# Down projection of a decoder layer in plain fp32, with activations as stationary operand and tokens on the result's partitions

## What was changed

The down projection no longer uses split operands. ScalarE copies the turned z once, as plain fp32, into a buffer of three slots; that block is the stationary operand (128x128, one for each of two token tiles) and the unsplit weights (128x68, plain fp32) move. The result has tokens on its partitions, both token tiles in one bank; VectorE reads it there, earlier in its order of work. VectorE's eight LO parts, ScalarE's copy of the result and the two transposes are gone, as is the splitting of the weights at the start.

```diff
             def x2_down(i, j):
                 pe.wait_ge(*freed(i, "x2t", j))
                 if j == 0:
                     free(i, "mid")
                 for dt in range(2):
-                    last = three(bank("mid")[0:ARW, 0:T], lambda p: ar[:, 2 * j + dt, p, :],
-                                 lambda p: t_part[:, j % 2, p, dt * T:(dt + 1) * T],
-                                 j == 0 and dt == 0, j == 7 and dt == 1)
+                    for t in range(CT_):
+                        o = (dt * CT_ + t) * P
+                        last = mm(bank("mid")[:, t * P:t * P + ARW], zt_buf[:, j % 3, o:o + P], ar[:, 2 * j + dt, :],
+                                  start=j == 0 and dt == 0 and t == 0, stop=j == 7 and dt == 1,
+                                  skip_group_check=True)
                 last.then_inc(mid_used if j < 7 else bank_full[bank_of("mid", 0)], 1)
...
-            def mid_transpose(i):
-                pe.wait_ge(*freed(i, "mid"))
-                free(i, "midt")
-                for t in range(CT_):
-                    last = nc.tensor.transpose(bank("midt")[:, t * P:t * P + ARW], midt[0:ARW, t * P:(t + 1) * P],
-                                               ident[0:ARW, 0:ARW])
-                last.then_inc(bank_full[bank_of("midt", 0)], 1)
...
-            def x2t_hi_parts(i, j):
+            def x2t_copy(i, j):
                 act.wait_ge(*full(i, "x2t", j))
-                if j >= 2:
-                    act.wait_ge(mid_used, (i - 1) * 7 + j - 1)
-                activation(t_part[:, j % 2, HI, :], bank("x2t", j)[:, :], ACT.Copy).then_inc(x2t_hi, 1)
+                if j >= 3:
+                    act.wait_ge(mid_used, (i - 1) * 7 + j - 2)
+                activation(zt_buf[:, j % 3, :], bank("x2t", j)[:, :],
+                           ACT.Copy).then_inc(bank_free[bank_of("x2t", j)], 1)
...
-            def mid_copies(i):
-                act.wait_ge(*full(i, "mid"))
-                activation(midt[0:ARW, :], bank("mid")[0:ARW, 0:T],
-                           ACT.Copy).then_inc(bank_free[bank_of("mid", 0)], 1)
...
             def late_split():
                 dve.wait_ge(late_loaded, 16 * 7)
-                v.tensor_reduce(row_sums[:], ar_staged.rearrange("p (n e) -> p e n", n=NT_), AX.X,
+                v.tensor_reduce(row_sums[:], ar[:].rearrange("p n e -> p e n"), AX.X,
                                 ALU.add).then_inc(a_summed, 1)
                 split(wq, w_staged, CT_, -1.0)
-                split(ar, ar_staged, NT_)
...
-            def x2t_lo_parts(i, j):
-                dve.wait_ge(x2t_hi, (i - 1) * 8 + j + 1)
-                v.tensor_tensor(t_part[:, j % 2, LO, :], bank("x2t", j)[:, :],
-                                t_part[:, j % 2, HI, :].bitcast(F32),
-                                ALU.subtract).then_inc(bank_free[bank_of("x2t", j)], 1)
...
             def mid_normed(i):
-                dve.wait_ge(*full(i, "midt"))
+                dve.wait_ge(*full(i, "mid"))
                 dve.wait_ge(mean_ready, (i - 1) * CT_ + CT_)
                 for t in range(CT_):
-                    last = v.scalar_tensor_tensor(md[:, t, :], bank("midt")[:, t * P:t * P + ARW], rstd[:, 1, t:t + 1],
+                    last = v.scalar_tensor_tensor(md[:, t, :], bank("mid")[:, t * P:t * P + ARW], rstd[:, 1, t:t + 1],
                                                   mean_part[:, t, :], ALU.mult, ALU.add)
...
                 if ffn:
                     ln_finish(i - 1, 1)
                     mid_means(i)
+                    mid_normed(i)
                 residual(i, 0)
```

More of the change, by code:

```diff
@@ L40, in bank_of @@
             "q": n % 3, "qt": 3 + n % 2, "y": 5 + 2 * (n % 2), "yt": 6,
-            "x2t": (7, 6, 4)[n % 3], "rowa": 3, "mid": 5, "midt": 3, "gated": 5, "delta": (2, 3, 2, 3, 6, 7, 5, 4)[n % 8]}[stage]
+            "x2t": (7, 6, 4)[n % 3], "rowa": 3, "mid": 5, "gated": 5, "delta": (2, 3, 2, 3, 6, 7, 5, 4)[n % 8]}[stage]
 def products(ffn, rest):
@@ L49, in products @@
     ffn_a = [("x2t", j, 0) for j in range(8)] + [("mid", 0, 0)] if ffn else []
-    midt = [("midt", 0, 0)] if ffn else [("rowa", 0, 0)]
+    rowa = [] if ffn else [("rowa", 0, 0)]
     ffn_b = [("gated", 0, 0)] if ffn else []
@@ L53, in products @@
     if not rest:
-        return ffn_a + midt + ffn_b + ffn_c
+        return ffn_a + ffn_b + ffn_c
     deltas = [ffn_c[:CH], ffn_c[CH:]]
@@ L60, in products @@
     out = [("qk", 0, 0)] + heads("k", 0, 4) + ffn_a + heads("av", 0, 2) + turned(0, 0, 1) + [("qk", 1, 0)]
-    out += midt + [("g", 0, 0)] + turned(0, 2, 3) + heads("k", 1, 4) + heads("mt", 0, 3) + ffn_b
+    out += rowa + [("g", 0, 0)] + turned(0, 2, 3) + heads("k", 1, 4) + heads("mt", 0, 3) + ffn_b
     out += heads("av", 1, 2) + turned(1, 0, 1) + deltas[0] + [("qk", 2, 0), ("g", 1, 0)] + turned(1, 2, 3)
@@ L118, in build @@
         wo = sb("wo", [P, OT_, T])
-        ar = sb("ar", [P, NT_, 2, ARW], F32R)
+        ar = sb("ar", [P, NT_, ARW])
         b2 = sb("b2", [P, D], F32R)
@@ L143, in build @@
         e_buf = sb("e_buf", [P, D])
+        zt_buf = sb("zt_buf", [P, 3, 512])
         t_part = sb("t_part", [P, 2, 2, 512], F32R)
@@ L152, in build @@
         row_sums = sb("row_sums", [P, ARW])
-        midt = ybuf[:, 0, :]
         md = sb("md", [P, CT_, ARW])
@@ L227, in build @@
         y_made, y_square, y_guard, y_r = sem("y_made"), sem("y_square"), sem("y_guard"), sem("y_r")
-        x2t_hi, mid_used = sem("x2t_hi"), sem("mid_used")
+        mid_used = sem("mid_used")
         gate_step, gate_diff, gate_exp = sem("gate_step"), sem("gate_diff"), sem("gate_exp")
@@ L251, in build @@
         w_staged = ybuf[:].rearrange("p a t -> p (a t)")
-        ar_staged = x2[:, 0, 0:NT_ * ARW]
         block = stack.enter_context(nc.Block())
@@ L281, in late_consts @@
                 sp.wait_ge(wk_ready, 1)
-                for dst, src in ((w_staged, wqt), (wv[:], wvt), (wo[:], wot), (ar_staged, art), (x2[:, 1, :], bt),
+                for dst, src in ((w_staged, wqt), (wv[:], wvt), (wo[:], wot), (ar[:].rearrange("p n e -> p (n e)"), art), (x2[:, 1, :], bt),
                                  (bo8[:], bo), (g16[:], g)):
@@ L587, in heads @@
                 turned_first(0)
-                if ffn:
-                    mid_transpose(i)
                 qk(i, 1)
@@ L819, in heads @@
                     for j in range(3):
-                        x2t_hi_parts(i, j)
+                        x2t_copy(i, j)
                 ct_split_hi(i, 0)
@@ L827, in heads @@
                     for j in range(5, 8):
-                        x2t_hi_parts(i, j)
+                        x2t_copy(i, j)
                 exp_keys(i, 0)
-                if ffn:
-                    mid_copies(i)
                 et_hi_parts(i, 0, 0)
@@ L1133, in mid_normed @@
             def mid_normed(i):
-                dve.wait_ge(*full(i, "midt"))
+                dve.wait_ge(*full(i, "mid"))
                 dve.wait_ge(mean_ready, (i - 1) * CT_ + CT_)
                 for t in range(CT_):
-                    last = v.scalar_tensor_tensor(md[:, t, :], bank("midt")[:, t * P:t * P + ARW], rstd[:, 1, t:t + 1],
+                    last = v.scalar_tensor_tensor(md[:, t, :], bank("mid")[:, t * P:t * P + ARW], rstd[:, 1, t:t + 1],
                                                   mean_part[:, t, :], ALU.mult, ALU.add)
-                last.then_inc(bank_free[bank_of("midt", 0)], 1)
+                last.then_inc(bank_free[bank_of("mid", 0)], 1)
             def key_min(i, h, c):
@@ L1224, in step @@
                     dve.wait_ge(gate_step, r * 8 + n[0])
-                dve.wait_ge(*freed(i, "midt"))
+                dve.wait_ge(*freed(i, "mid"))
                 logits = md[:, :, ER:ARW]
@@ L1375, in heads @@
                 if ffn:
-                    x2t_lo_parts(i, 0)
                     z_stats(i - 1, 3)
-                    x2t_lo_parts(i, 1)
                     ln_prepare(i - 1, 1)
[L1380 to L1392, removed]
+                for c in range(CH):
+                    key_min(i, 0, c)
                 if ffn:
@@ L1405, in heads @@
                 if ffn:
-                    mid_normed(i)
                     gates(i)
@@ L1511, in rest @@
             def rest(i):
-                x2t_lo_parts(i, 0)
                 z_stats(i - 1, 3)
                 ln_prepare(i - 1, 1)
-                for j in range(1, 8):
-                    x2t_lo_parts(i, j)
                 ln_finish(i - 1, 1)
```

## The computation

```python
x = _layernorm(x + attn(x, bv_q, bv_k, bv_v))
x = _layernorm(x + xattn(x, ctx, ctx, Wq, Wk, Wv, Wo, bo, g))
x = _layernorm(x + ffn(x, router_w, A, B))

def ffn(x, router_w, A, B):           # E = 4 experts, R = 16, D = 2048
    logits = flat @ router_w.T
    topk_vals, topk_idx = jax.lax.top_k(logits, 2)
    gates = softmax(logits with all but the top two at -inf)
    mid = jnp.einsum('tf,erf->ter', flat, A)
    all_deltas = jnp.einsum('ter,eor->teo', mid, B) * 4.0
    return jnp.einsum('te,teo->to', gates, all_deltas)
```

## Baseline

| | |
|---|---|
| time before, median of 3 runs | 2469.44 us (2469.1 to 2470.16) |
| time of the profiled execution | 2470.6 us |
| its span | 2468.9 us |
| TensorE matmul busy | 2392.3 us, 97% |
| VectorE busy | 1898.4 us, 77% |
| ScalarE busy | 1492.2 us, 60% |
| GpSimd busy | 1025.6 us, 42% |
| mean granted TensorE clock | 0.989 of full speed |

### Profiler output for the unedited kernel

The page is one execution under the profiler, slowest core; times in us unless marked ns, Lnnn a source line. Parts: engine busy times, 40 slices in busy tenths (PEclk is TensorE's granted clock), DMA queues, the critical chain, the costliest instruction groups (busy, mean ns, idle before and its releaser), DMA issues.

```text
span 2468.9 us, 49956 instructions
## 1 busy us (share of the span) xinstructions
PE 2392.3 (97%) x15300; PEld 2078.1 (84%) x15300; DVE 1898.4 (77%) x4446; ACT 1492.2 (60%) x4754; POOL 1025.6 (42%) x833
## 2 busy tenths in 40 slices
PE   3999999999999999999999999999999999999995
PEld 3898888988888888898888889888898988889884
DVE  6677777877777877878877778777778778778776
ACT  2383764838557484674837658485674847648373
POOL 5063351624526163361624517154361533616241
PEclk8999999999999999999999999999999999999998
DMA  5112131202212111122111212012122121311100
GB/s 207 44 35 69 70 103 70 76 29 87 86 70 95 60 53 69 70 95 78 47 58 73 100 70 87 35 70 86 70 95 77 36 69 70 101 72 68 36 36 35
DMA packets 51404, 176.33 MB, mean 71 GB/s; under 512 B 5024, under 2 KB 5152, under 8 KB 46752
## 3 DMA queue, kind: packets, MB, share of 16 engines
q1 hardware_dynamic: 51104, 172.70, 19.7%
HBM read 139.13 MB, written 33.55 MB: 70 GB/s over the span
## 4 chain that ended last, share of the span: by engine, by line
PE 65%; issue 14%; POOL 12%; ACT 5%; DVE 3%; DMA 0%; POOLq 0%; ACTq 0%; SPq 0%; DVEq 0%
PE bank L354 13%; PE bank L356 13%; PE bank L355 13%; PE bank L365 7%; PE bank L376 7%; POOL e_buf L971 5%; PE bank L398 3%; POOL c_part L960 2%; PE bank L492 2%; PE bank L446 2%; POOL c_part L936 2%; ACT e_buf L690 2%; PE bank L548 2%; POOL yr L976 2%; PE bank L518 1%
## 5 line engine op out<-in xcount | busy, mean ns | idle before, releaser
L756 ACT ACTIVATE e_buf<-bank,qmin 128x64 f32<-128x64 f32 x1024 | 309.6, 325 | 147.4 <-DVE e_buf L1290 146.1
L971 POOL TENSOR_TENSOR e_buf<-e_buf,qrden 128x512 f32<-128x512 f32 x256 | 268.2, 1050 | 225.4 <-DVE qrden L1305 219.6
L354 PE MATMUL bank<-ct_part,t_part 128*128 128x256 f32 x1024 | 308.8, 302 | 21.5 <-DVE t_part L1163 20.4
L354 PE MATMUL bank<-m_part,t_part 128*128 128x256 f32 x1024 | 311.4, 304 | 4.6 <-DVE t_part L1314 1.7
L355 PE MATMUL bank<-ct_part,t_part 128*128 128x256 f32 x1024 | 289.9, 283 | 0.0
L356 PE MATMUL bank<-ct_part,t_part 128*128 128x256 f32 x1024 | 289.7, 283 | 0.0
L355 PE MATMUL bank<-m_part,t_part 128*128 128x256 f32 x1024 | 289.0, 282 | 0.0
L356 PE MATMUL bank<-m_part,t_part 128*128 128x256 f32 x1024 | 288.7, 282 | 0.0
L1163 DVE TENSOR_TENSOR t_part<-bank,t_part 128x512 fp32r<-128x512 f32 x256 | 173.5, 689 | 122.0 <-ACT t_part L701 118.3
L966 POOL TENSOR_TENSOR rstd<-ve,minus_half 128x2 f32<-128x2 f32 x48 | 33.1, 689 | 562.9 <-DVE ve L1204 560.3
L701 ACT ACTIVATE t_part<-bank 128x512 fp32r<-128x512 f32 x256 | 149.6, 597 | 161.8 <-PE bank L356 136.2
(11 more groups left out here) (153 smaller groups left out, 7091.1 us busy)
## 6 DMA issues: line engine op xcount, KB each, us to landing
xt_buf<-in_xt SPq DMA_DIRECT2D x64, 512.0 KB, 5.7
raw<-in_ctx SPq DMA_DIRECT2D x64, 512.0 KB, 4.8
xa<-in_x SPq DMA_DIRECT2D x64, 512.0 KB, 4.9
raw<-in_ctxt SPq DMA_DIRECT2D x64, 512.0 KB, 3.4
out<-x SPq DMA_DIRECT2D x32, 1024.0 KB, 4.1
vb<-in_bv_v SPq DMA_DIRECT2D x1, 1024.0 KB, 7.1
x<-in_bt SPq DMA_DIRECT2D x1, 1024.0 KB, 9.2
x<-in_art SPq DMA_DIRECT2D x1, 544.0 KB, 9.2
```

Source lines behind the costliest of these rows:

```text
L354: mm(dst, stat(HI), mov(HI), start=first, stop=False)
L756: one = activation(e_buf[:, o + h * LD:o + (h + 1) * LD], bank("q", s)[:, h * LD:(h + 1) * LD], ACT.Exp, bias=qmin[:, s % 2, h:h + 1], sca ...
L971: tt(v, v, qrden[:, n % 2, :].unsqueeze(2).to_broadcast([P, LH, LD]), ALU.mult).then_inc(q_norm, 1)
```

## Expected

The prediction took TensorE, 97% busy, to bound the kernel. Its terms, 27.6 for the products - 3 - 2 - 3, summed to about +19 us, giving 2488 us with a range of 2472 to 2497.

## On the chip

The kernel now needs 0.75% more time.

| | before | after |
|---|---|---|
| time, median | 2469.61 us (4 runs, 2469.1 to 2470.16) | 2487.07 us (4 runs, 2486.36 to 2491.82) |
| ratio | | 1.0075, 95% interval 1.0057 to 1.0092 |
| span of the profiled execution | 2468.9 us | 2485.4 us |

A forecast was written before the change was run, and what follows sets the result against it.

The forecast's parts named there:

- the pace of a half: Down projection in the loop: each half of a plain fp32 product takes 0.115 us, adding 27.6 us over 15 sequences.
- the transposes left out: Loop of the down projection: dropping two transposes gives back about 0.22 us a sequence, 3 us together.
- The weights not split at the start: Kernel start: TensorE's one long wait gets shorter by the 2.0 us of the split that falls away.
- The last sequence alone: Last sequence, waiting for VectorE and ScalarE: an estimated 3 us less for the LO step, copy and transposes.
- The rival of the prediction: Down projection: halves start about 0.07 us apart, a j costs 0.56 us, total 2445 us; chance of faster 0.11.

## Looking back

### Why the prediction came out right, and which terms were mis-sized

The prediction was 2488 us, slower; measured were 2487.07. It read that TensorE, 97% busy, sets the time, and that plain fp32 products with 68 moving columns would be paced by the load of their 128-column stationary block. That step is right and is the main cause of the measured outcome. But two errors of other steps partly cancelled: the products were priced 8.7 us too high, and a loss of about 6 us on VectorE was not foreseen. That the sum came within 1 us is luck.

**Main cause: eight weight loads of 128 columns replace six fp32r products.** Before, the 68 weight columns were stationary, 256 tokens moved, and six matmuls started 0.115 us apart. Now the tokens are stationary, each plain fp32 product is executed as two halves, and eight halves with a 128-column load each start 0.106 us apart on average, though only 68 columns move. A step j of the down projection went from 1.13 to 1.29 us, the eight steps of a pass cost 1.26 us more, and 15 passes 18.9 us. With the moving columns widened from 68 to 128 the kernel took 2488.94 us, 1.9 more than the changed kernel: these moving columns do not set the pace. With the stationary block cut to 64 columns (half of the tokens left out) the halves started 0.067 us apart, their loads 0.059, and the kernel took 2471.7 us: the loaded columns do. That run had been expected at 2443 us; 0.15 us a block were lost where its narrow loads meet the transposes.

The Trainium skill, "TensorE: Matmul & The Clock Gate", section "LDWEIGHTS (loading the stationary operand)", gives a load as its number of columns divided by 1.2, in ns: 107 for 128 columns, 53 for 64. The traces come near it in the distance from one load to the next, 0.111 and 0.059 us; the recorded duration of a single load is longer, 0.19 and 0.14.

**Mis-sized: the pace of a half.** The prediction took 0.115 us for a half, from the one product of this form in the trace before, and 0.23 us more a step j, 27.6 us in the loop. Measured are 0.106 us, 0.16 us a step and 18.9 us. The term was 8.7 us too high. Within a block the halves start 0.112 us apart, so the estimate was nearly right there; but the first half of most blocks takes only 0.062 us, which the eight times 0.115 leaves out.

**Not foreseen: VectorE's jump back to the start of its loop became slower.** The prediction said that VectorE's work counts only where TensorE waits for it, and hardly anywhere did it. After the change TensorE waited 7.5 us, in 14 of 15 passes, for a mask that the change does not touch. It is VectorE's first work after the jump, and it comes at least 1.29 us after the start of the work ahead of the jump instead of 0.92. The jump itself, from the end of its branch to the first instruction at the loop's start, takes 0.83 to 1.17 us instead of 0.45 to 0.52. On the way into the loop and after leaving it, where no jump back is taken, it is on time (idle 0.48 and 0.45 us before it, against 0.87 to 1.24 between). With the mask moved ahead of the jump it was on time and the jump was short again (0.45 us), but the jump had to wait for the mask and began 0.5 us later, and the kernel took 2486.8 us, no less. With eight tiny instructions put back into VectorE's loop, where eight LO parts had stood, the jump took 0.45 us as before the change, TensorE's wait for the mask was gone, and the kernel took 2481.16 us. So 5.9 of the 17.5 us come from what the change did to VectorE's jump, and about 11.6 from all the rest of it. The prediction's own sum with the right pace of a half is 2469.6 + 18.9 - 3 - 2 - 3 = 2480 us, close to the 2481.16 us without this loss.

What makes the jump slow is narrowed down, but not settled. Two runs, one with another order of the same body and one with eight instructions more, had the short jump, so it is not the length of the body alone. The packets of the instruction queue (8192 bytes each) differ in one thing. In all 14 passes of the changed kernel one of them starts 0.67 to 0.98 us ahead of the end of the branch, and the first instruction at the loop's start follows 1.79 to 1.88 us after the start of that packet: where the packet is late, the jump ends late. The kernel before and the one with eight tiny instructions have no such packet in the 2.5 us ahead of the jump. With the mask moved it is there, but 1.33 to 1.63 us ahead of the branch's end, and the jump is short. A second packet, 0.5 to 0.9 us after GpSimd's own jump, is there in all four kernels and does not tell them apart. This fits a jump that has to wait for a fetch of instructions begun shortly ahead of it. The packets do not name the engine that they serve, so it is an explanation and not shown.

The Trainium skill, "Runtime: NRT & Kernel Launch", section "Instruction fetch mechanics", says that a taken branch whose target lies outside the two pages of instructions at hand waits for a fetch. No run here shows on which page the target lay.

**As predicted: the transposes left out** gave back 0.22 us a pass, 3.3 us together. **The weights not split at the start**: the first transpose of z comes 2.45 us earlier (2.0 predicted). **The last sequence alone**: 2.6 us shorter (3 predicted); there TensorE had waited 1.9 us for VectorE's LO parts and 0.5 us for ScalarE's copy, and both waits are gone.

**The rival of the prediction**, halves 0.07 us apart by the recorded starts of the one product before, fell: eight in a row start 0.106 us apart on average. The short distance was a true reading, as in most blocks of the changed kernel the first two halves start 0.062 us apart as well, but it holds for the first half alone. The distance from a matmul well before the product to one well behind it was the better measure, 8% too high for the eight.

### What to carry to other kernels

Before operands are swapped so that few columns move, count the loads: price a matmul by the load of its stationary block where few columns move, and count a plain fp32 product twice. Here 68 moving columns cost nearly as much as 128. Time saved on an engine that is not the bottleneck comes back only where the bottleneck waited for it: 81 us less on VectorE, with the copies and transposes left out at the end, gave about 5 us, at the start and at the end. When a wait grows that the change doesn't touch, look whether the late instruction is the first of a loop body, and try the loop with a few instructions more before blaming the work.

### What the runs showed of the hardware that was not expected

- VectorE's jump back, from the end of the branch to the first instruction at the loop's start, took 0.45 to 0.52 us before the change, 0.83 to 1.17 us after it, and 0.45 to 0.52 us again with eight tiny instructions put in (2487.07 and 2481.16 us for the kernel), or with one instruction moved from the start of the loop to its end. The extra time varied between passes (idle before the mask 0.87 to 1.24 us) and with it the period, 150.68 to 151.13 us; before the change the first 14 periods lay within 149.24 and 149.36.
- Blocks of 64-column loads between transposes with 128-column loads lost 0.15 us a block at the borders: the first load of a block started with its matmul and not ahead of it, so that halving the load saved 15 us and not 43. Loads of 68 columns between the same transposes lost nothing in the kernel before (four transposes and six products in 1.13 us).
